# A fused decoder layer on one core: early loads, zero fill, a PSUM bank, the routing plan and TensorE's last four steps rearranged

**Profile.** One profiled execution on the slowest core, in us unless ns is written; L12 is line 12 of the kernel. 1 busy time (PEld: TensorE's weight loads), 2 busy tenths in 40 slices (PEclk: granted clock), 3 DMA queues, 4 the chain that ended last, 5 costly groups with the idle time before them and its releaser, 6 DMA issues.

```text
span 1089.0 us, 38750 instructions
## 1 busy us (share of the span) xinstructions
PE 897.6 (82%) x14299; PEld 732.2 (67%) x14299; DVE 680.9 (63%) x2070; ACT 503.2 (46%) x1798; POOL 440.6 (40%) x485
## 2 busy tenths in 40 slices
PE   2656999899998999999999997638999999999100
PEld 2544678688787877878787875426888888888100
DVE  1124578778787887888888887623444444444598
ACT  1333446556465565656565552204555555555100
POOL 4000034435354353535444444542555555555200
PEclk9768899999999999999999998658999999999655
DMA  6999034451111111111111122313545454444697
GB/s 213 420 428 401 13 96 132 113 178 46 32 46 30 34 42 32 47 32 46 32 46 32 42 71 80 110 32 112 160 157 160 157 160 157 159 158 151 220 316 265
DMA packets 82675, 140.48 MB, mean 129 GB/s; under 512 B 14144, under 2 KB 67008, under 8 KB 80448
## 3 DMA queue, kind: packets, MB, share of 16 engines
q1 hardware_dynamic: 62272, 66.64, 20.6%
q0 software_dynamic: 17920, 37.84, 10.1%
q10 hardware_dynamic: 2304, 33.56, 7.3%
HBM read 62.29 MB, written 75.69 MB: 127 GB/s over the span
## 4 chain that ended last, share of the span: by engine, by line
PE 75%; DMA 9%; DVE 7%; POOL 3%; issue 3%; ACT 2%; another core or an unknown queue 1%; DVEq 0%; SPq 0%; POOLq 0%; ACTq 0%
PE TA L522 8%; PE S L522 8%; PE S L731 7%; PE QQ L716 6%; PE KK L716 6%; PE KK L551 5%; PE QQ L551 5%; PE QQ L542 4%; PE KK L531 4%; DMA c_t<-in_ctxT 4%; DMA resid<-in_x 4%; DVE w L1208 3%; PE S L604 3%; PE TB L586 3%; PE TB L517 2%
## 5 line engine op out<-in xcount | busy, mean ns | idle before, releaser
L1264 POOL DMA_INDIRECT expert_rows<-hrow,slot x128 | 124.1, 969 | 288.5 <-DVE slot L1104 239.5
L1307 POOL DMA_INDIRECT results<-v_s,dcol x160 | 153.6, 960 | 134.7 <-issue 84.3
L1271 POOL DMA_INDIRECT token_lists<-tid,slot x128 | 126.0, 984 | 39.0 <-issue 39.0
L731 PE MATMUL S<-w,v_t 128*128 x320 | 102.1, 401 | 0.1
L716 PE MATMUL QQ<-w,kblk 128*128 x320 | 83.3, 383 | 0.0
L716 PE MATMUL KK<-w,kblk 128*128 x320 | 82.8, 382 | 0.0
L1170 DVE COPY v_s<-S 128x256 f32<-128x256 f32 x160 | 68.0, 425 | 23.2 <-PE S L731 8.7
L522 PE MATMUL TA<-w,c_t 128*128 128x512 f32 x128 | 68.6, 661 | 10.5 <-DMA c_t<-in_ctxT 10.5
L531 PEld LDWEIGHTS KK<-w 32*32 32x32 f32 x4096 | 43.6, 110 | 37.7 <-issue 37.5
L1279 POOL TENSOR_TENSOR resid<-resid,y 128x256 f32<-128x256 f32 x32 | 23.9, 746 | 111.0 <-DVE y L962 110.3
L1163 DVE TENSOR_TENSOR ao<-QQ,ao 128x128 f32<-128x128 f32 x80 | 23.3, 292 | 70.3 <-ACT ao L871 69.4
(11 more groups left out here) (224 smaller groups left out, 2141.7 us busy)
## 6 DMA issues: line engine op xcount, KB each, us to landing
expert_rows<-resid ACTq DMA_DIRECT2D x16, 2048.0 KB, 29.6
soft<-expert_rows SPq DMA_DIRECT2D x160, 128.0 KB, 2.1
w<-results SPq DMA_DIRECT2D x32, 512.0 KB, 4.7
w<-in_w SPq DMA_DIRECT2D x5, 2048.0 KB, 11.4
c_t<-in_ctxT SPq DMA_DIRECT2D x32, 128.0 KB
out<-soft SPq DMA_DIRECT2D x32, 128.0 KB, 3.5
resid<-in_x SPq DMA_DIRECT2D x3, 1024.0 KB, 15.4
results<-v_s,dcol POOLq DMA_INDIRECT x160
```

The lines of the kernel that those rows point to most:

```text
L731: mm(S[:, 2 + st.par(3), 0:D], agT[:, st.par(3), :], w2[:, bass.ds(e, 1), :].rearrange("p o d -> p (o d)"), start=True, stop=True).then_in ...
L1264: gp.indirect_dma_start(out=expert_rows_d, out_offset=bass.IndirectOffsetOnAxis(ap=slot[:, st.par(C), k:k + 1], axis=0), in_=hrow[:, st.pa ...
L1271: gp.indirect_dma_start(out=list_d, out_offset=bass.IndirectOffsetOnAxis(ap=slot[:, st.par(C), k:k + 1], axis=0), in_=tid[:, st.par(C), k: ...
L1307: gp.indirect_dma_start(out=results_d, out_offset=bass.IndirectOffsetOnAxis(ap=dcol[:, st.par(SCATTER, 8):st.par(SCATTER, 8) + 1], axis=0) ...
```

**Starting point.**

| what | value |
|---|---|
| median of 3 runs | 1089.56 us (1086.81 to 1094.1) |
| the profiled execution, its own time | 1090.67 us |
| its span in the trace | 1089.0 us |
| TensorE matmul busy | 897.6 us (82%) |
| VectorE, ScalarE, GpSimd busy | 680.9, 503.2, 440.6 us |
| mean granted TensorE clock | 0.906 of full speed |
| GB/s in the slices 0 to 5 of 27.2 us each | 213, 420, 428, 401, 13, 96 |
| bytes on the queue of the zero fill (q10) | 33.56 MB |
| TensorE busy of 25 us, from 25, 50, 75, 100 and 125 us on | 18.34, 10.98, 20.47, 13.79, 24.77 us |
| chain that ended last | PE 75%, DMA 9%, DVE 7%, POOL 3%, issue 3%, ACT 2% |

**Computes.**

```python
x = x + attn(layernorm(x), ...)            # causal, chunks of 64, 16 heads, feature maps on q and k
x = x + xattn(layernorm(x), ctx, ctx, ...) # per token: 16 x 16 scores between heads, softmax, values
x = x + ffn(x, ...)                        # RMS norm, 32 routed experts (top 4), one shared expert

def attn(x):
    q, k, v = (proj(w) for w in (wq, wk, wv))
    q = (q @ fq1.T + b1) * (q @ fq2.T + b2)
    k = (k @ fk1.T + b3) * (k @ fk2.T + b4)
    s = where(tril, qc @ kc.T, 0)          # within each chunk; inputs are one chunk long
    o = rms_norm_per_head(s @ vc)
    return o @ wo.T

def ffn(x):                                # per token
    topk_w, topk_ids = top_k(softmax(h @ gate_w.T), 4)
    routed = sum over k of w_k * (silu(g) * u) @ w2[e_k],  g, u = split(h @ w13[e_k])
    shared = (silu(h @ sg) * (h @ su)) @ sd
    return routed + shared
```

**Change tried.**

- Head: the small weights of the fold and of the shared expert are loaded through ScalarE's queue; the constants are split into those that the fold needs (c_head) and the rest; VectorE clears the product buffers instead of GpSimd; x tiles 2 to 15 are loaded up front, and tiles 16 to 31 at step 10.
- Fill: the zeros are set after the first constants, and the fill is issued once c_setup is signalled.
- Bank: the transpose of att goes to bank 3 instead of bank 1, which Q is projected into; the context has four buffers instead of two, and is loaded up to four tiles ahead.
- Plan: expert numbers and row loads come before the token lists are read; the sums over the lists go between the first expert steps, and the wait for the plan moves to expert step 2.
- In the steps after 32 TensorE takes the weighted values in one run first, and the down product and the position matmuls last.

```diff
-        c_t = sb("c_t", [P, 2, KC, P])
+        c_t = sb("c_t", [P, 4, KC, P])
...
-        list_f = lists[:, 1, :].rearrange("p (c l) -> p c l", c=EC)
-        list_i = lists[:, 0, :].rearrange("p (c l) -> p c l", c=EC).bitcast(I32)
+        list_f = c_t[:, 3].rearrange("p k t -> p (k t)").rearrange("p (c l) -> p c l", c=EC)
+        list_i = c_t[:, 2].rearrange("p k t -> p (k t)").rearrange("p (c l) -> p c l", c=EC).bitcast(I32)
...
-        X_PARTS = [(0, 1), (1, 2), (2, 8), (8, 16), (16, 24), (24, 32)]
+        X_PARTS = [(0, 1), (1, 2), (2, 16), (16, 32)]
         assert X_PARTS[-1][1] == NT
         x_in = [sem(f"x_in{n}") for n in range(len(X_PARTS))]
-        c_in = [sem("c_in0"), sem("c_in1")]
+        c_in = [sem(f"c_in{n}") for n in range(4)]
...
-        def pipeline(eng, step):
+        def pipeline(eng, step, drain=None):
             for n in range(STEPS):
-                step(Step(eng, n // 2, n % 2))
+                (drain if drain and n > NT else step)(Step(eng, n // 2, n % 2))
...
-            for n, name in enumerate(("fq1", "fq2", "fk1", "fk2")):
-                sp.dma_start(f_t[:, n, :], a[name]).then_inc(s["fold_in"], 16)
-            sp.dma_start(f_b[:], a["fb"]).then_inc(s["fold_in"], 16)
-            sp.dma_start(hn_w[:], a["hn_w"]).then_inc(s["fold_in"], 16)
-            sp.dma_start(w_o_raw[:], a["woT"].rearrange("(k p) d -> p k d", p=P)).then_inc(s["fold_in"], 16)
             def load_x(part):
                 a_, b_ = X_PARTS[part]
                 sp.dma_start(resid[:, a_:b_, :], x_d[a_ * P:b_ * P, :].rearrange("(t p) d -> p t d", p=P)).then_inc(x_in[part], 16)
-            for t in range(2):
-                load_x(t)
-                sp.dma_start(c_t[:, t, :, :], ctxT_d[:, :, bass.ds(t * P, P)]).then_inc(c_in[t], 16)
+            def load_c(t):
+                sp.dma_start(c_t[:, t % 4, :, :], ctxT_d[:, :, t * P:(t + 1) * P]).then_inc(c_in[t % 4], 16)
+            load_x(0)
+            load_x(1)
...
-            sp.dma_start(nw[:], a["nw"].to_broadcast([P, D])).then_inc(s["w_in"], 16)
-            sp.dma_start(w_gate[:], a["gateT"].rearrange("(k p) e -> p k e", p=P)).then_inc(s["w_in"], 16)
-            sp.dma_start(w_sgu[:, :, 0, :], a["sg"].rearrange("(k p) f -> p k f", p=P)).then_inc(s["w_in"], 16)
-            sp.dma_start(w_sgu[:, :, 1, :], a["su"].rearrange("(k p) f -> p k f", p=P)).then_inc(s["w_in"], 16)
-            sp.dma_start(w_sd[:], a["sd"]).then_inc(s["w_in"], 16)
-            sp.wait_ge(s["setup_done"], 1)
+            load_x(2)
+            for t in range(4):
+                load_c(t)
+            sp.wait_ge(s["c_setup"], 1)
...
-                if st.n < 2:
-                    load_x(2 + st.n)
                 if st.n == HEAD:
                     sp.wait_ge(z_in, 16 * FILLS)
-                    load_x(4)
-                    load_x(5)
-                if not st.fixed or 2 <= st.n < NT:
-                    st.wait("kv_ps", A2)
-                    gate(sp, s["tick"])
-                    sp.dma_start(c_t[:, st.q, :, :], ctxT_d[:, :, bass.ds(st.n * P, P)]).then_inc(c_in[st.q], 16)
+                    load_x(3)
+                if 4 <= st.n < NT:
+                    sp.wait_ge(s["kv_ps"], st.n - 3)
+                    load_c(st.n)
...
-            sp.wait_ge(sent[0], 16 * TOPK * (NT // 2))
-            sp.wait_ge(sent[1], 16 * TOPK * (NT // 2))
-            sp.dma_start(list_i[0:ER, :, :], list_d[0:E * CAP, :].rearrange("(c r p) o -> r c (p o)", c=EC, p=P)
-                         ).then_inc(s["lists_in"], 16)
             sp.wait_ge(s["eid_ok"], 1)
             for par in range(2):
                 sp.wait_ge(h_sent[par], 16 * TOPK * (NT // 2))
...
             for n in range(4):
                 load_rows(n, n)
+            for par in range(2):
+                sp.wait_ge(sent[par], 16 * TOPK * (NT // 2))
+            sp.dma_start(list_i[0:ER, :, :], list_d[0:E * CAP, :].rearrange("(c r p) o -> r c (p o)", c=EC, p=P)
+                         ).then_inc(s["lists_in"], 16)
...
                     st.wait("oT_ok", A2)
+                    st.wait("attT_ok", T2 + 1)
                     project(S[:, 3, 0:D], oT, w_o, "wo_ps")
...
-                    pe.wait_ge(c_in[st.par(A2)], st.dma(A2))
-                    project(TA[:], c_t[:, st.par(A2)], W_kv.rearrange("p k n d -> p k (n d)"), "kv_ps")
+                    pe.wait_ge(c_in[st.tile(A2) % 4], 16 * (st.tile(A2) // 4 + 1))
+                    project(TA[:], c_t[:, st.tile(A2) % 4], W_kv.rearrange("p k n d -> p k (n d)"), "kv_ps")
...
                     st.wait("att_ok", T2)
-                    st.wait("attT_ok", T2 + 1)
+                    st.wait("x1_ok", A2)
                     st.wait("s_ok", A1)
-                    flip(S[:, 1, D:2 * D], att, "attT_ps")
+                    flip(S[:, 3, D:2 * D], att, "attT_ps")
...
                     st.wait("Q_cp", A2 + 1)
-                    st.wait("attT_ok", T2)
                     st.wait("x1T_ok", A2)
                     project(S[:, 1, 0:D], x1T, W_q, "Q_ps")
...
+            def drain(st):
+                if st.on(T2):
...
+                    weighted(st, 0, NP)
+                if st.on(C):
...
+                    flip(TB, hrow[:, st.par(C), :], "hT_ps")
...
+                if st.on(C):
+                    project(TB[:, D:D + E], hT, w_gate, "gu_ps")
...
+                if st.on(T1):
...
+                    scores(st, 0, NP)
...
+                if st.on(T2):
...
+                    flip(S[:, 3, D:2 * D], att, "attT_ps")
...
+                if st.on(T2):
+                    st.wait("x2_ok", T2 + 1)
+                    st.wait("s_ok", A1)
+                    mm(S[:, 2, 0:D], ident[:], b_x[:, 3, :], start=True, stop=False)
+                    st.wait("attT_ok", T2)
+                    project(S[:, 2, 0:D], attT, W_o, "Wo_ps", biased=True)
+                if st.on(C):
+                    st.wait("act_ok", C)
+                    st.wait("topi_ok", C)
+                    mm(TB[:, 0:D], act_s[:], w_sd[:], start=True, stop=True).then_inc(s["dn_ps"], 1)
+                    st.wait("mask_ok", C)
+                    st.wait("seen_ok", C + 1)
+                    mm(TB[:, D:D + E], before[:], mask_h[:], start=True, stop=False)
+                    mm(TB[:, D:D + E], ones_h[:], seen[:, st.par(C), :], start=False, stop=True).then_inc(s["pos_ps"], 1)
+            pipeline(pe, step, drain)
...
-            pe.wait_ge(s["table_ok"], 3)
-            for c in range(EC):
-                mm(S[:, 0, 0:MT], list_f[0:ER, c, :], hot[0:ER, c, :], start=(c == 0), stop=(c == EC - 1))
             for c in range(EC):
                 mm(S[0:2, 1, 0:MT], ecol[0:ER, c, :], hot[0:ER, c, :], start=(c == 0), stop=(c == EC - 1))
             for c in range(EC):
-                mm(S[:, 3, 0:E], ones[0:ER, :], past[0:ER, c, :], start=(c == 0), stop=(c == EC - 1))
-            for c in range(EC):
                 last = mm(S[:, 2, 0:MT], ones[0:ER, :], hot[0:ER, c, :], start=(c == 0), stop=(c == EC - 1))
             last.then_inc(s["table_ps"], 1)
-            pe.wait_ge(s["plan_ok"], 1)
+            def list_sums():
+                pe.wait_ge(s["table_ok"], 3)
+                for c in range(EC):
+                    mm(S[:, 0, 0:MT], list_f[0:ER, c, :], hot[0:ER, c, :], start=(c == 0), stop=(c == EC - 1))
+                for c in range(EC):
+                    last = mm(S[:, 3, 0:E], ones[0:ER, :], past[0:ER, c, :], start=(c == 0), stop=(c == EC - 1))
+                last.then_inc(s["table_ps"], 1)
+            pe.wait_ge(s["eid_ok"], 1)
             pe.wait_ge(s["experts_in"], 16 * (EXPERT_LOADS + 4))
...
+                if st.n == 2:
+                    list_sums()
+                    pe.wait_ge(s["plan_ok"], 1)
...
+            for n, name in enumerate(("fq1", "fq2", "fk1", "fk2")):
+                act.dma_start(f_t[:, n, :], a[name]).then_inc(s["fold_in"], 16)
+            act.dma_start(f_b[:], a["fb"]).then_inc(s["fold_in"], 16)
+            act.dma_start(hn_w[:], a["hn_w"]).then_inc(s["fold_in"], 16)
+            act.dma_start(w_o_raw[:], a["woT"].rearrange("(k p) d -> p k d", p=P)).then_inc(s["fold_in"], 16)
+            act.dma_start(w_sgu[:, :, 0, :], a["sg"].rearrange("(k p) f -> p k f", p=P)).then_inc(s["w_in"], 16)
+            act.dma_start(w_sgu[:, :, 1, :], a["su"].rearrange("(k p) f -> p k f", p=P)).then_inc(s["w_in"], 16)
+            act.dma_start(w_sd[:], a["sd"]).then_inc(s["w_in"], 16)
+            act.dma_start(w_gate[:], a["gateT"].rearrange("(k p) e -> p k e", p=P)).then_inc(s["w_in"], 16)
+            act.dma_start(nw[:], a["nw"].to_broadcast([P, D])).then_inc(s["w_in"], 16)
...
             act.wait_ge(s["setup_done"], 1)
+            act.wait_ge(s["c_setup"], 1)
...
-                    copy(attT[:], tiles(S[:, 1, D:2 * D]), "attT_ok")
+                    copy(attT[:], tiles(S[:, 3, D:2 * D]), "attT_ok")
...
-            act.wait_ge(s["plan_ok"], 1)
             def step2(st):
                 if st.on(0):
```

(159 more changed lines are left out.)

**Estimate beforehand.** The prediction took TensorE, 82% busy, to bound the kernel. It summed 1089.6 - 14 (head) - 12 (loop) - 8 (plan) + 2 (last four steps) = 1057.6 us, predicting 1058 us, range 1040 to 1075 us.

**Outcome.** Run time went down by 4.2%.

The changed kernel took 1045.76 us (median of 4 runs, 1043.02 to 1049.37), the kernel before 1091.83 us beside it (4 runs). The ratio is 0.9583, with a 95% interval of 0.9528 to 0.9638: some 4.2% faster, and inside the range that was forecast. The traces hold 1089.0 us before and 1045.9 us after, a difference of 43.1 us.

A forecast was written before the change was run, and what follows sets the result against it.

The forecast's parts named there:

- Head: Opening token steps: starting fold and fill some 5 us earlier, with reads queued ahead, gains 10 to 20 us, taken as 14.
- the crawl: At the fill's start, 1 to 1.7 MB of early x and context reads are still under way and slow beside it.
- Loop: Steady token loop: the new bank removes the query projection's 17.2 us wait for the attT copy; net gain 12 us.
- Plan: Before the experts: numbers and row loads run under the list's transfer, second expert step begins near 735.5 us; gain 8 us.
- Last four steps: Output projection goes ahead of the down product, which VectorE needs before the next tile's sum: loss of about 2 us.

**Why the prediction was right, and where a size was off.**

The main cause of the 43 us is that TensorE no longer stands idle behind reads in the head (22 us) and behind one copy in the loop (15 us). With the early reads of x and context put back behind the fill the kernel took 1062.1 us instead of the about 1044 us that the changed kernel comes to on that chip, TensorE waited 15.7 us for the sum that hung on x and 11.0 us for the context, and the fifth tile started at 125.9 instead of 101 to 108 us. With the transposed att put back in its old bank it took 1055.5 us, and TensorE waited 17.8 us for that copy again.

- **Head: right in kind, mis-sized.** The step said that 1 to 1.7 MB of the early reads would still be under way when the fill starts and would crawl beside it, and gave the head 14 us out of 10 to 20. It measured 22.2 us, and 24.9 to 29.8 us in four more traces with the same head. When the fill was issued, at 19.85 us, at most 0.34 MB was left; the x tiles were in at 22.5 us, and TensorE waited for neither x nor context. In the trace where the fill came earliest, at 17.95 us, up to 0.85 MB was left, near the amount that was feared. It was in 2.7 us later, with only 0.03 MB of the fill moved by then, and that head was the shortest, 100.8 us. So the crawl is the part that didn't come. The start was taken too early as well: the fold was to start 5 us ahead of its former 15.4 us and started at 14.2 us (12.0 to 13.0 in the four others), since its inputs came in only at 13.0 us, and the fill was 2.3 to 4.2 us earlier. Meanwhile the queues moved about 350 GB/s from 9 us up to the fill's start, 6.1 MB by 21 us. The mechanism the step feared is real: with the fill issued at 12 us instead of 19.9 the kernel took 1067.5 us, and the same x read took 60.2 us instead of 14.9.
- **Why a small read crawls beside the fill.** With the fill running, 768 KB of x needed 39.7 us (20 GB/s) while 420 GB/s moved in all. Packets and MB of the fill's queue and of SyncE's, kernel before, 26 to 60 us:

```profile
q10 hardware_dynamic: 918, 13.39, 93.3%
q1 hardware_dynamic: 894, 0.90, 7.5%
```

The two queues moved almost the same number of packets, of 14.6 KB and of 1.0 KB, so the bytes went 15 to 1. The Trainium skill, "DMA: Bandwidth & Descriptors", section "Queues, rings and completion order", says that each DMA engine goes round its queues packet by packet. The trace agrees with such turns, 918 packets against 894 as the profile counts them, but no run here varied the row sizes.
- **Loop: right.** The forecast was that the bank would remove a 17.2 us wait (200 to 655 us) and that other engines would take back a part, 12 us net. Tiles 4 to 31 went 15.2 us faster, and the wait over the same tiles had been 20.8 us (150 to 655 us): about a quarter was taken back. With the old bank alone they took 514.6 us, 12.9 us more than the 501.7 of the changed kernel.
- **Plan: right.** Forecast 8 us, measured 6.9: from the last slot to the third transpose it is 20.9 us instead of 27.8, and 27.6 us with the old order alone put back. The end of the lists' transfer was taken as unchanged, but beside the row loads the transfer needs 3.47 us instead of 2.16, and it ends 17.1 us after the last slot instead of 14.8.
- **Last four steps: the loss wasn't shown.** The forecast was a loss of 2 us, as VectorE takes the down product ahead of the next tile's sum. The stage took 68.4 us in both kernels. With the usual order put back alone it took 67.5 us, and 67.5 to 68.8 us in five traces with the second order. The order of VectorE was read rightly, and one step is 0.4 to 1.1 us longer by it, but the next is 0.1 to 0.9 us shorter. What the step left out is GpSimd: its eight scatters and a sum set the last 13.2 us in every trace, whatever TensorE's order.
- **The end.** The experts and the sums took 1.1 us more in the changed kernel, 346.2 to 348.2 us in all seven traces that have most of the change, against 345.4 before. What causes this wasn't tried.

The sum came to -32 us and the spans to -43. The head's 8 us are most of the difference, with the loop's 3 and the last steps' 2; the plan and the experts took about 1 us each back.

**What to carry to other kernels.**

Look for reads that are asked for beside a large fill or store: their price is the wait of whoever needs them, not their bytes, and here it went away only where nearly all of them had landed when the large transfer took the engines. Moving the large transfer ahead can cost more than it brings: 8 us earlier cost 22 us here. Where one engine's result bank is shared by a group that must wait for a reader and by one that need not, another bank can win back most of the wait if the next work covers the copy, here 15 of 21 us. A second order of work on TensorE brings nothing where the stage waits for another engine, here for GpSimd's scatters.

**What the runs showed that was not expected.**

- ScalarE is held by issuing the fill. In the changed kernel's chain of waits, where the DMA waits were, pieces such as these stand (ScalarE's queue, start us and us of one issue):

```profile
40.70 1.70 ACTq L847
42.42 1.77 ACTq L847
```

The sixteen issues take 0.34 to 1.77 us each and 16.9 us in all over the first four steps (3.17, 4.23, 5.18 and 4.32). They took 16.4 us in the kernel before too, where the chain ran through the waits for DMA transfers instead. The Trainium skill, "DMA: Bandwidth & Descriptors", section "Issuing engines are not separate DMA queues", says that the time to initiate a DMA is usually small relative to the DMA; here it is small beside 32 us to landing, yet it lies on the path of the first steps. Behind the fill it isn't small: with the early reads put back, SyncE's issue of one context tile of 128 KB took 31.19 us.

- Moving the small loads to ScalarE's queue didn't bring the fold's inputs sooner by themselves: woT (256 KB), issued at 3.91 us, needed 9.1 us to land instead of 2.9, and the fold waited for it, where before it had waited for GpSimd's constants until 14.3 us. The same section of the Trainium skill says that transfers started from different engines run on the same DMA engines and interleave. The trace agrees: SyncE's queue moved 4.6 MB and ScalarE's 1.1 MB by 19.85 us. That woT is slower because both load at once is likely, but no run separates it.
- The head varies more than the rest from execution to execution: four traces with the same head have the fifth tile's scores at 100.8, 103.9, 105.5 and 105.7 us, and a fifth at 108.4, while for tiles 4 to 31 the four of these five that have the new bank lie within 4 us (498.0 to 501.7). TensorE's granted clock goes with it: from 24 to 100 us it was 0.80 of full speed in the trace with 108.4 us, 0.85 to 0.86 in the three with 103.9 to 105.7 us, and 0.89 in the one with 100.8 us. From 24 us to the fifth tile's scores the same matmuls were busy 70.0 us in the slowest and 63.0 to 65.8 us in the others. From 45 to 60 us the clock was 0.77 in the slowest trace and 1.00, the higher level (2.4 GHz), in the four others. A change of 3 us is better read from its own stage than from medians.
